# Cross-attention turns and context moved by half a unit in the self-attention loop of a two-layer decoder

## Chip, cores and metric

The kernel runs on one core of a Trainium2 chip. The metric is the time of one execution on the device in microseconds (us), median of several runs. The engines are named as the profile names them: PE (TensorE matmuls), PEld (its weight loads), DVE (VectorE), ACT (ScalarE), POOL (GpSimd), SP (SyncE). Each runs its own list of instructions in the order in which it was written, and waits on semaphores that the others raise.

## What is computed

A decoder of two layers on x of shape (2, 512, 128), each layer with self-attention, cross-attention to a context of 77 rows, and a mixture of experts. The change lies where the second layer's self-attention and its cross-attention run beside each other:

```python
x = x + _L1_attn_ref(_layernorm(x), w_q, w_k, w_v, w_o)          # 16 heads of 64, causal
x = x + _L1_xattn_ref(_layernorm(x), ctx_1024, Wq, bq, Wk, bk, Wv, bv, Wo, bo)

def _L1_xattn_ref(x, ctx, ...):                                   # 16 heads of 8
    scores = einsum('bhsd,bhnd->bhsn', Q, K) / SCALE              # 77 scores a row
    topk_scores, topk_indices = top_k(scores, 32)                 # the 32 largest
    w = softmax(topk_scores)
    context = einsum('bhsk,bhskd->bhsd', w, V[topk_indices])
    return context @ Wo.T + bo
```

## The kernel before

Tokens stand in eight tiles of 128 rows. **Self-attention** runs over 32 pairs of heads j, 8 for each block of 256 rows. A step of the loop is a *unit* U (0 to 47). In the blocks k = 0 and 2 a pair is one unit; in the blocks 1 and 3 it is two, one for each 128 rows, so that there the pair's values are summed at every second unit. In unit U the engines do, in this order:

- PE: `scores(U+2)` (`cat_mem` matmuls and one by `later_t`), sometimes `project_qk` and `project_v` of a later pair (`xt_hi`, `wT_hi`), `turn(U)` (six to eight transposes at L2183 of the divided exponentials `pr`, of which a part lies in `w_mem`, into banks 4 and 5), then at some units `values` (`prT` by `v_all`, x28 matmuls where a row block is long).
- ACT: `evac_qk` (L1539), `exps(U+2)` (L1555), `evac_pt(U)` (L1562, the copy of what `turn` wrote).
- DVE: `row_max(U+2)` (L1101), `row_inv(U+1)` (L1107), at some units `evac_cat` (L1113, the copy of what `values` wrote).
- POOL: `divide(U+1)` (L687).

`turn(U)` also waits for `evac_qk`, because `project_qk` writes bank 4 as `turn` does.

**Cross-attention** is cut into 16 *pieces* n (256 rows by four heads). Each has steps r in consecutive units: pieces 0 to 3 have r = 0 to 3 in the units 12 to 27; pieces 4 to 9 have r = 0 to 2 in the units 29 to 46. In a piece's own steps PE computes its scores (matmuls `kh,qc`), DVE picks the 32 largest of every row in four rounds of eight (MAX8 at L1155, MATCH_REPLACE8 at L1165; from piece 4 on two rounds stand in step 2, with `evac_cat` between them at even units), POOL runs `shift`. What belongs to piece n-1 runs one piece later, in the steps of piece n:

- POOL in step 0: `gone` (L716), then `divide(U+1)`, then `pick` (L723), which finishes the weights.
- PE: `weights_x(n-1, 0)` and `weights_x(n-1, 1)` (the turn of the weights of 128 rows each: four transposes at L2245, `ex_mem`), and `context(n-1)` (8 matmuls `vh,sel_mem`, 16 in the trace).
- ACT: `weights_T(n-1, 0)` and `(n-1, 1)` (L1604, the copies of the two turns), `evac_cx` (L1598, the copy of the context).

All of it, and every block's output projection (`project_out`, at the units 9, 25, 33), norm and query turns (`norm_two` and `queries`, at the units 10, 26, 34, 39, 47 and 11, 27, 35) and cross-attention output (`context_T`, `project_context`, at the units 36 and 44, 37 and 45) share **PSUM bank 7**. Each writer of the bank waits first for the copy of what the writer before left there; in the code this is the tuple `seven`. From unit 47 on the pieces are driven by other loops.

Of the kernel before, what the change touches and what calls it, by code (L numbers as in the profile page):

```python
# [109 lines left out]
def decoder(nc, x_in, ctx_in, a0_wq, a0_bq, a0_wk, a0_bk, a0_wv, a0_bv, x0_wq, x0_bq, x0_wk, x0_bk, x0_wv,  # L110
# [5 lines left out]
    with ExitStack() as held:  # L116
# [1290 lines left out]
        def _(act):  # L1407
# [22 lines left out]
            for b in range(B):  # L1430
                act.wait_ge(neg_max_ready, b + 1)
                for i in range(TB):
                    n = S - P * i
# [144 lines left out]
            def scores(n, t, bank):  # L1578
                act.wait_ge(half_ps, 2 * n + t + 1)
                if n >= 2:  # L1580
                    act.wait_ge(gone_ready, n - 1)
                    act.wait_ge(dif_ready, n - 1)
                act.activation(sc[n % 2][:, t, :, :].rearrange("p h n -> p (h n)"), ps[:, bank, 0:4 * NC], ACT.Copy)\
                   .then_inc(half_ready, 1)
# [9 lines left out]
            def evac_cx(n, bank):  # L1594
                act.wait_ge(cx_ps, n + 1)
                if n >= 8:
                    act.wait_ge(cn_ready, 2 * (n // 4 - 1))
                act.activation(cx[:, n // 4 % 2, n % 4, :], ps[:, bank, 0:8 * (DX + 1)], ACT.Copy).then_inc(cx_ready, 1)  # L1598

            def weights_T(n, t, bank):  # L1600
                act.wait_ge(pkT_ps, 2 * n + t + 1)
                if n >= 1:
                    act.wait_ge(cx_ps, n)
                act.activation(pkT[t][:, :, :], tiles(bank)[0:NC], ACT.Copy).then_inc(pkT_ready, 1)  # L1604
# [14 lines left out]
            for U in range(NU):  # L1619
                n, r = piece_of(U)  # L1620
                spare = ps[:, 7, 0:2 * P]
                for j in range(3, 4 * NP):
                    if U == FIRST[j] - 3:
                        evac_qk(j, 4)
                        if j in (NP + 2, 2 * NP + 2):
                            tokens_high(j // NP + 1)
                for j in range(2, 4 * NP, 2):
                    if U == FIRST[j] - 1:
                        evac_v(j, 6)
                for k in range(3):  # L1630
                    if U == STAGE[k + 1] + 3:
                        evac_qc(k, spare)
                if U == 12:
                    scores(0, 1, 7)
                if U == 13:
                    scores(1, 1, 7)
                if U == 28:
                    scores(4, 0, 7)
                if r == 0 and n + 1 in EARLY:
                    scores(n + 1, 0, 7)  # L1640
                if r == 2 and n >= 1:
                    weights_T(n - 1, 1, 7)
                if U + 2 < NU:
                    exps(U + 2)
                evac_pt(U)
                if U == 4:
                    norm_T(7)
                if U == 11:
                    scores(0, 0, 7)
                if U == 12:  # L1650
                    scores(1, 0, 7)
                if U == 28:
                    scores(4, 1, 7)
                if r == 0 and n + 1 in EARLY:
                    scores(n + 1, 1, 7)
                if r == 1 and n >= 1:
                    weights_T(n - 1, 0, 7)
                if r == 2 and n >= 1:
                    evac_cx(n - 1, 7)
                if r == 2:  # L1660
                    weights_x(n)
                for k in range(3):
                    if U == STAGE[k + 1] + 2:
                        norm_two(k, qnT_ps, qnT_ready, spare)
                for k in range(2):
                    if U == OUT[k]:
                        evac_cn(k, spare)
                    if U == OUT[k] + 3:
                        norm_two(k, gnT_ps, gnT_ready, spare)
# [121 lines left out]
        def _(pe):  # L1791
# [438 lines left out]
            def scores_x(n, t, bank, *free):  # L2230
                k = n // 4
                for signal, count in free:
                    pe.wait_ge(signal, count)
                pe.wait_ge(qc_ready, k + 1)
                at = 2 * P * (k % 2) + t * P
                mm(ps[:, bank, 0:4 * NC], qc[:, at:at + P], kh[:, k // 2, 4 * (n % 4):4 * (n % 4) + 4, :])\
                    .then_inc(half_ps, 1)
                return ((half_ready, 2 * n + t + 1),)

            def weights_x(n, t, bank, *free):  # L2240
                for signal, count in free:
                    pe.wait_ge(signal, count)
                pe.wait_ge(pk_ready, n + 1)
                for h in range(4):
                    last = pe.transpose(tiles(bank)[0:NC, h, :], pk[n % 2][:, t, h, :], ident[:, :])  # L2245
                last.then_inc(pkT_ps, 1)
                return ((pkT_ready, 2 * n + t + 1),)

            def context(n, bank, *free):
                for signal, count in free:  # L2250
                    pe.wait_ge(signal, count)
                pe.wait_ge(pkT_ready, 2 * n + 2)
                for t in range(2):
                    for h in range(4):
                        at = (4 * t + h) * (DX + 1)
                        last = mm(ps[:, bank, at:at + DX + 1], pkT[t][:, h, :], vh[:, n // 8, 4 * (n % 4) + h, :])
                last.then_inc(cx_ps, 1)
                return ((cx_ready, n + 1),)
# [35 lines left out]
            for U in range(NU):  # L2294
                n, r = piece_of(U)
                if U + 2 < NU:
                    scores(U + 2)
                for j in range(3, 4 * NP):
                    if U == FIRST[j] - 3:
                        if U:  # L2300
                            pe.wait_ge(ptc_ready, U)
                        project_qk(j, 4)
                        taken = j + 1
                for k in range(3):
                    if U == STAGE[k + 1] + 3:
                        seven = queries(k, spare, *seven)
                for j in range(2, 4 * NP, 2):
                    if U == FIRST[j] - 1:
                        project_v(j, 6, weighted)
                        projected = j // 2 + 1  # L2310
                if U == 12:
                    seven = scores_x(0, 1, 7, *seven)
                if U == 13:
                    seven = scores_x(1, 1, 7, *seven)
                if U == 28:
                    seven = scores_x(4, 0, 7, *seven)
                if r == 0 and n + 1 in EARLY:
                    seven = scores_x(n + 1, 0, 7, *seven)
                if r == 2 and n >= 1:
                    seven = weights_x(n - 1, 1, 7, *seven)  # L2320
                turn(U, taken)
                for j in range(1, 4 * NP):
                    if U == FIRST[j]:
                        values(j - 1, projected)
                        weighted = j
                if U == 4:
                    for signal, count in seven:
                        pe.wait_ge(signal, count)
                    norm_T(7)
                    seven = ((xnT_ready, 8),)  # L2330
                if U == 11:
                    seven = scores_x(0, 0, 7, *seven)
                if U == 12:
                    seven = scores_x(1, 0, 7, *seven)
                if U == 28:
                    seven = scores_x(4, 1, 7, *seven)
                if r == 0 and n + 1 in EARLY:
                    seven = scores_x(n + 1, 1, 7, *seven)
                if r == 1 and n >= 1:
                    seven = weights_x(n - 1, 0, 7, *seven)  # L2340
                if r == 2 and n >= 1:
                    seven = context(n - 1, 7, *seven)
                for k in range(3):
                    if U == STAGE[k + 1] + 1:
                        seven = project_out(k, spare, *seven)
                    if U == STAGE[k + 1] + 2:
                        seven = norm_two(k, qn_ready, qnT_ps, qnT_ready, spare, *seven)
                for k in range(2):
                    if U == OUT[k]:
                        seven = context_T(k, spare, *seven)  # L2350
                    if U == OUT[k] + 1:
                        seven = project_context(k, spare, *seven)
                    if U == OUT[k] + 3:
                        seven = norm_two(k, gn_ready, gnT_ps, gnT_ready, spare, *seven)
# [252 lines left out]
```

## Time and profile before

| | us |
|---|---|
| median of 3 runs | 621.08 (619.82 to 621.29) |
| the profiled execution | 621.08, of which its span is 619.3 |
| PE busy | 542.8 (88%) |
| DVE busy | 409.9 (66%) |
| ACT busy | 294.3 (48%) |
| POOL busy | 223.5 (36%) |

The span runs from the first instruction to the last; 1.8 us lie around it. The mean clock granted to TensorE over the span was 0.964 of full speed. The self-attention loop with the pieces in it runs from some 200 to 420 us. The view of busy time by stage tells which engine has no idle time left there, the timeline tells the order and the gaps: a row's bracket holds the idle time of the engine ahead of it and what ended that.

### The profile page before, as it was taken

To read this page: it belongs to the slowest core of one execution; us is meant where nothing else is said; L and a number is where in the kernel's file an instruction comes from. 1 tells how busy PE (TensorE), PEld (TensorE's weight loads), DVE (VectorE), ACT (ScalarE), POOL (GpSimd) and SP (SyncE) were. 2 spreads that over 40 slices of the span, in tenths; PEclk is the share of its full clock that TensorE was granted. 3 is DMA by queue.
4 is the path that set the end of the run, shared out by engine and by line. 5 is a ranking of instruction groups with operands and counts; after the bars stand their busy time and mean duration, and the time that the engine had idled before them with its cause. 6 is when DMAs were issued, how large, how long until landed. Compare 5 with 4: busy or idle time off the path is not lost.

```text
span 619.3 us, 12159 instructions
## 1 busy us (share of the span) xinstructions
PE 542.8 (88%) x3982; PEld 425.0 (69%) x3982; DVE 409.9 (66%) x2225; ACT 294.3 (48%) x726; POOL 223.5 (36%) x227
## 2 busy tenths in 40 slices
PE   4888679997899899989998889968799988999997
PEld 2565347875667566768667656657577877989997
DVE  3566765533544598776697998876768889534643
ACT  2342314324775576663763645545575555222221
POOL 4016830002433464562552655542623432420000
PEclk9997989998999999998999979889899999789999
DMA  4500102404000000000000000003600000000000
GB/s 132 177 1 14 45 20 68 130 25 153 2 2 1 0 2 2 2 1 1 2 2 1 2 3 2 1 1 103 190 11 11 13 19 19 22 23 1 26 1 10
DMA packets 23050, 19.17 MB, mean 31 GB/s; under 512 B 2048, under 2 KB 18508, under 8 KB 22989
## 3 DMA queue, kind: packets, MB, share of 16 engines
q1 hardware_dynamic: 22477, 17.36, 9.2%
q0 software_dynamic: 512, 1.05, 0.6%
q8 instruction: 33, 0.54, 0.4%
q14 instruction: 28, 0.23, 0.1%
HBM read 15.38 MB, written 3.01 MB: 30 GB/s over the span
## 4 chain that ended last, share of the span: by engine, by line
PE 60%; DVE 23%; ACT 10%; issue 4%; POOL 1%; another core or an unknown queue 1%; DMA 1%; DVEq 0%; ACTq 0%
PE ps L1793 51%; DVE wk L1165 6%; DVE top L1155 4%; PE ps L2183 3%; DVE nmax L1101 3%; ACT prT L1562 2%; DVE sel_mem L994 2%; ACT w_mem L1555 2%; PE ps L2245 1%; ACT pr L1555 1%; ACT w_lo L1681 1%; DVE xn L1128 1%; PE ps L2366 1%; DVE sel_mem L1289 1%; PE ps L1805 1%
## 5 line engine op out<-in xcount | busy, mean ns | idle before, releaser
L1165 DVE MATCH_REPLACE8 wk<-top,wk 128x77 f32<-128x77 f32 x384 | 80.6, 225 | 0.8 <-issue 0.8
L1101 DVE TENSOR_REDUCE nmax<-ps 128x2 f32<-128x256 f32 (+1 forms) x64 | 51.2, 821 | 41.3 <-PE ps L1793 39.5
L687 POOL TENSOR_TENSOR w_mem<-w_mem,rinv 128x256 f32<-128x256 f32 (+3 forms) x44 | 53.3, 1223 | 52.7 <-DVE rinv L1107 52.2
L1289 DVE TENSOR_TENSOR sel_mem<-gr,ps 128x512 f32<-128x512 f32 x47 | 32.3, 687 | 53.5 <-ACT gr L1736 52.6
L1155 DVE MAX8 top<-wk 128x8 f32<-128x77 f32 x384 | 58.3, 225 | 2.1 <-issue 0.9
L1736 ACT ACTIVATE gr<-ps 128x512 f32<-128x512 f32 x47 | 28.1, 598 | 61.2 <-PE ps L1793 61.2
L1793 PE MATMUL ps<-cat_mem 64*128 64x512 f32 (+7 forms) x272 | 54.4, 480 | 1.5 <-ACT cat_mem L1539 1.5
L716 POOL TENSOR_SCALAR wk<-wk 128x616 f32<-128x616 f32 x16 | 28.1, 1755 | 59.4 <-DVEq L1169 59.2
L1555 ACT ACTIVATE w_mem<-ps,nmax 128x128 f32<-128x128 f32 (+3 forms) x88 | 44.5, 519 | 10.0 <-DVE nmax L1101 9.9
L1793 PE MATMUL ps<-prT,cat_mem 128*64 128x128 f32 x640 | 44.2, 287 | 0.0
L611 POOL TENSOR_TENSOR rstd<-var_eps,minus_half 128x4 f32<-128x4 f32 x8 | 8.2, 1026 | 97.8 <-DVE var_eps L831 97.7
L1562 ACT ACTIVATE prT<-ps 128x768 f32<-128x768 f32 (+1 forms) x48 | 42.6, 887 | 0.8 <-PE ps L2183 0.7
L1539 ACT ACTIVATE cat_mem<-ps 128x512 f32<-128x512 f32 x32 | 19.1, 598 | 45.3 <-PE ps L1793 45.3
L1793 PEld LDWEIGHTS ps<-prT,cat_mem 128*64 128x64 f32 x640 | 36.5, 143 | 5.9 <-issue 4.8
L1793 PE MATMUL ps<-later,ident 128*128 128x512 bf16 (+1 forms) x141 | 38.6, 402 | 1.8 <-ACT sel_mem L1604 0.7
L687 POOL TENSOR_TENSOR pr<-pr,rinv 128x768 f32<-128x768 f32 (+3 forms) x20 | 26.7, 1343 | 30.9 <-DVE rinv L1107 30.8
L2183 PE MATMUL ps<-ident,w_mem 128*128 128x128 f32 x212 | 29.6, 280 | 7.5 <-issue 4.0
L1793 PE MATMUL ps<-x_hi,w_hi 128*128 128x256 f32 x128 | 35.6, 311 | 0.3 <-issue 0.3
L1793 PE MATMUL ps<-fd,sel_mem 128*128 128x128 f32 x256 | 34.7, 279 | 1.0 <-DVE sel_mem L1289 1.0
L1793 PEld LDWEIGHTS ps<-fd,sel_mem 128*128 128x128 f32 x256 | 31.9, 195 | 1.6 <-DVE sel_mem L1289 1.6
L1793 PEld LDWEIGHTS ps<-vh,sel_mem 77*128 77x128 f32 x256 | 31.1, 199 | 2.4 <-issue 2.3
L1793 PE MATMUL ps<-x_hi,w_lo 128*128 128x256 f32 x128 | 32.6, 286 | 0.0
(346 smaller groups left out, 1369.0 us busy)
## 6 DMA issues: line engine op xcount, KB each, us to landing
w_mem<-in_L_ffn_W_dram SPq DMA_DIRECT2D x12, 256.0 KB, 3.1
f_mem<-in_L_ffn_Wg_dram SPq DMA_DIRECT2D x8, 256.0 KB, 2.7
f_mem<-in_L_ffn_Wu_dram SPq DMA_DIRECT2D x8, 256.0 KB, 3.0
f_mem<-in_L_ffn_Wd_dram SPq DMA_DIRECT2D x8, 256.0 KB, 3.6
sel_mem<-in_L_ffn_W_dram SPq DMA_DIRECT2D x4, 256.0 KB, 4.0
xs_dram<-zero SPq DMA_DIRECT2D x1, 960.0 KB, 6.1
ys_dram<-f_mem SPq DMA_DIRECT2D x15, 64.0 KB, 1.5
xs<-xs_dram SPq DMA_DIRECT2D x3, 256.0 KB, 3.1
```

The costliest lines, as they stand in the source:

```text
L687: pool.tensor_tensor(pr[s][:, :, at:at + n], pr[s][:, :, at:at + n], rinv[:, i % 8, :].unsqueeze(2).to_broadcast([P, 2, n]), ALU.mult)\
L716: pool.tensor_scalar(wk[q][:, :, :, :], wk[q][:, :, :, :], NEG, None, ALU.is_le)\
L1101: dve.tensor_reduce(nmax[:, i % 8, :], ps[:, 2 * s:2 * s + 2, at:at + (c + 1) * P], X, ALU.max, negate=True).then_inc(nmax_ready, 1)
L1155: dve.max(top[q][:, t, h, 8 * r:8 * r + 8], src[:, t, h, :]).then_inc(top_step, 1)
L1165: dve.match_replace(wk[q][:, t, h, :], top[q][:, t, h, 8 * r:8 * r + 8], src[:, t, h, :], GONE).then_inc(top_step, 1)
L1289: dve.tensor_tensor(hg[s][:, :], gr[s][:, :], ps[:, 2 * s + 1, :], ALU.mult)\
L1539: act.activation(qk_place(j), ps[:, bank, :].rearrange("p (w n) -> p w n", w=2), ACT.Copy)\
L1555: act.activation(pr[U % 3][:, h, at:at + (c + 1) * P], ps[:, 2 * s + h, at:at + (c + 1) * P], ACT.Exp, bias=nmax[:, i % 8, h:h + 1], accum ...
L1562: act.activation(prT[U % 3][:, :, 0:n], ps[:, 4:6, 0:n], ACT.Copy).then_inc(ptc_ready, 1)
L1736: act.activation(gr[j % 2][:, :], ps[:, 2 * (j % 2), :], ACT.Relu).then_inc(gr_ready, 1)
L1793: return pe.matmul(dst, lhsT, rhs, start=start, stop=stop, skip_group_check=shared)
L2183: last = pe.transpose(tiles(4 + h)[:, k, :], pr[U % 3][:, h, k * P:(k + 1) * P], ident[:, :])
```

## The change

In the steps 1 and 2 of the pieces, on PE and on ACT, three operations change places around `turn(U)` on PE, and around `exps(U+2)` and `evac_pt(U)` on ACT:

| operation of piece n-1 | before | now |
|---|---|---|
| `weights_x` / `weights_T` (n-1, 0) | step 1, behind the unit's turn and values | step 1, ahead of the unit's turn |
| `weights_x` / `weights_T` (n-1, 1) | step 2, ahead of the turn | step 1, behind the turn and values |
| `context` / `evac_cx` (n-1) | step 2, behind the turn and values | step 2, ahead of the turn |

The operations themselves, their number and all of DVE, POOL and SP stay the same. Nine pairs of steps are touched: units 17/18, 21/22, 25/26 (pieces 1 to 3) and 30/31, 33/34, 36/37, 39/40, 42/43, 45/46 (pieces 4 to 9).

```diff
@@ ACT
                 if r == 0 and n + 1 in EARLY:
                     scores(n + 1, 0, 7)
+                if r == 1 and n >= 1:
+                    weights_T(n - 1, 0, 7)
                 if r == 2 and n >= 1:
-                    weights_T(n - 1, 1, 7)
+                    evac_cx(n - 1, 7)
                 if U + 2 < NU:
                     exps(U + 2)
                 evac_pt(U)
...
                 if r == 1 and n >= 1:
-                    weights_T(n - 1, 0, 7)
-                if r == 2 and n >= 1:
-                    evac_cx(n - 1, 7)
+                    weights_T(n - 1, 1, 7)
                 if r == 2:
                     weights_x(n)
@@ PE
+                if r == 1 and n >= 1:
+                    seven = weights_x(n - 1, 0, 7, *seven)
                 if r == 2 and n >= 1:
-                    seven = weights_x(n - 1, 1, 7, *seven)
+                    seven = context(n - 1, 7, *seven)
                 turn(U, taken)
...
                 if r == 1 and n >= 1:
-                    seven = weights_x(n - 1, 0, 7, *seven)
-                if r == 2 and n >= 1:
-                    seven = context(n - 1, 7, *seven)
+                    seven = weights_x(n - 1, 1, 7, *seven)
```

On PE at the units 17 and 18 (a minus is the order before, a plus the new one; L2183 is `turn`, L2245 `weights_x`, `vh,sel_mem` the context, `prT,cat_mem` values, `cat_mem` and `later_t` the scores of a later unit):

```order
+L2245 MATMUL ps<-ident,ex_mem 77x128 x4
 L2183 MATMUL ps<-ident,pr 128x128 x8
 L2245 MATMUL ps<-ident,ex_mem 77x128 x4
 L1793 MATMUL ps<-cat_mem 128x384 x2
 L1793 MATMUL ps<-later_t,ident 128x128 x2
-L2245 MATMUL ps<-ident,ex_mem 77x128 x4
-L2183 MATMUL ps<-ident,w_mem 128x128 x6
-L1793 MATMUL ps<-prT,cat_mem 64x128 x14
-L1793 MATMUL ps<-vh,sel_mem 128x9 x8
+L1793 MATMUL ps<-vh,sel_mem 128x9 x8
+L2183 MATMUL ps<-ident,w_mem 128x128 x6
+L1793 MATMUL ps<-prT,cat_mem 64x128 x14
```

One turn of weights now stands ahead of unit 17's turn, the other behind it, and the context stands ahead of unit 18's turn and values.

On ACT at the units 45 and 46 (L1604 are the copies of the weights, L1555 the exponentials of unit 47, L1562 the copies of the turns of the units 45 and 46, L1598 the copy of the context):

```order
-L1555 ACTIVATE pr,rsum<-ps,nmax 128x512 x2
-L1562 ACTIVATE prT<-ps 128x1024
-L1604 ACTIVATE sel_mem<-ps 77x512 x2
-L1562 ACTIVATE prT<-ps 128x2x384
-L1598 ACTIVATE sel_mem<-ps 128x72
+L1604 ACTIVATE sel_mem<-ps 77x512
+L1555 ACTIVATE pr,rsum<-ps,nmax 128x512 x2
+L1562 ACTIVATE prT<-ps 128x1024
+L1604 ACTIVATE sel_mem<-ps 77x512
+L1598 ACTIVATE sel_mem<-ps 128x72
+L1562 ACTIVATE prT<-ps 128x2x384
```

The first copy now stands ahead of the exponentials, the second where the first stood, and the copy of the context ahead of unit 46's copy of its turn.

## Rows read from the trace of the kernel before

**Rows 1.** The page's busy times: us, share of the span, instructions.

```profile
PE 542.8 (88%) x3982; PEld 425.0 (69%) x3982; DVE 409.9 (66%) x2225; ACT 294.3 (48%) x726; POOL 223.5 (36%) x227
```

**Rows 2.** Waits of PE, 228 to 420 us: total us, times, longest.

```profile
PE ps L1793 <- ACT sel_mem L1604: 6.8, 4, 2.9
...
PE ps L2219 <- ACT sel_mem L1604: 1.9, 1, 1.9
```

**Rows 3.** Busy us by stretch: length, engines, granted clock, DMA share, GB/s.

```profile
355.00:360.00 5.00, 3.80 (x19) 2.25 (x19) 4.66 (x38) 1.57 (x3) 0.00 (x0) 0.69 0.01 2
360.00:365.00 5.00, 5.00 (x38) 3.97 (x37) 4.93 (x31) 2.35 (x6) 4.15 (x3) 0.63 0.02 5
```

**Rows 4.** Timeline of PE, units 17 to 19: start, us, instruction, [idle before].

```profile
234.08 1.06 PE L2183 MATMUL ps<-ident,pr 128*128 128x128 f32 x8 [0.73 <-issue]
234.99 0.60 PE L2245 MATMUL ps<-ident,ex_mem 128*77 128x128 f32 x4
...
237.27 0.82 PE L2183 MATMUL ps<-ident,w_mem 128*128 128x128 f32 x6
...
241.58 1.13 PE L1793 MATMUL ps<-cat_mem 64*128 64x512 f32 x4
```

**Rows 5.** Timeline of PE, the turns of the units 21 and 22.

```profile
253.46 1.06 PE L2183 MATMUL ps<-ident,w_mem 128*128 128x128 f32 x8 [0.73 <-issue]
...
257.58 0.85 PE L2183 MATMUL ps<-ident,w_mem 128*128 128x128 f32 x6 [0.30 <-issue]
```

**Rows 6.** Timelines of PE, ACT and POOL, unit 33.

```profile
323.56 1.06 PE L2183 MATMUL ps<-ident,w_mem 128*128 128x128 f32 x8 [0.73 <-issue]
...
327.07 3.84 PE L1793 MATMUL ps<-woT,sel_mem 128*128 128x128 f32 x32 [2.00 <-ACT sel_mem L1604]
...
324.18 0.69 ACT L1555 ACTIVATE pr<-ps,nmax 128x512 f32<-128x512 f32 x1 [0.72 <-DVE nmax L1101]
...
325.52 1.02 ACT L1562 ACTIVATE prT<-ps 128x1024 f32<-128x1024 f32 x1
326.42 0.59 ACT L1604 ACTIVATE sel_mem<-ps 77x512 f32<-77x512 f32 x1
...
322.48 1.49 POOL L723 TENSOR_TENSOR ex_mem<-ex_mem,wk 128x616 f32<-128x616 f32 x1
```

**Rows 7.** Timelines of PE, POOL and DVE, units 42 and 43.

```profile
384.04 0.85 PE L2183 MATMUL ps<-ident,w_mem 128*128 128x128 f32 x6 [0.85 <-ACT prT L1562]
...
383.45 1.49 POOL L723 TENSOR_TENSOR ex_mem<-ex_mem,wk 128x616 f32<-128x616 f32 x1
...
388.47 1.22 DVE L1101 TENSOR_REDUCE nmax<-ps 128x2 f32<-128x1024 f32 x1
```

**Rows 8.** Timelines of PE, POOL and DVE, units 36 and 37.

```profile
349.09 1.04 PE L1793 MATMUL ps<-later,ident 128*128 128x512 bf16 x4 [0.69 <-ACT sel_mem L1604]
...
344.69 1.49 POOL L723 TENSOR_TENSOR ex_mem<-ex_mem,wk 128x616 f32<-128x616 f32 x1
...
352.04 1.21 DVE L1101 TENSOR_REDUCE nmax<-ps 128x2 f32<-128x1024 f32 x1
```

**Rows 9.** Timeline of DVE at the units 31, 40 and 46.

```profile
315.45 0.42 DVE L1113 COPY sel_mem<-ps 128x256 f32<-128x256 f32 x1
...
373.13 0.96 DVE L1101 TENSOR_REDUCE nmax<-ps 128x2 f32<-128x768 f32 x1 [2.07 <-PE ps L1793]
376.85 0.42 DVE L1113 COPY sel_mem<-ps 128x256 f32<-128x256 f32 x1
...
412.53 0.42 DVE L1113 COPY sel_mem<-ps 128x256 f32<-128x256 f32 x1 [0.88 <-PE ps L1793]
```

**Rows 10.** Timeline of PE: the contexts of the units 31, 40 and 46.

```profile
314.42 1.95 PE L1793 MATMUL ps<-vh,sel_mem 77*128 77x9 f32 x16
...
375.81 1.95 PE L1793 MATMUL ps<-vh,sel_mem 77*128 77x9 f32 x16
...
412.41 1.95 PE L1793 MATMUL ps<-vh,sel_mem 77*128 77x9 f32 x16
```

## The prediction

> **What bounds the kernel now.** I read the page first: PE is busy 88% of the span, DVE 66%, and no other engine over half [rows 1]. But the change touches only the self-attention loop, so the question is who sets the pace there. The busy times by stretch of 5 us answer it: in the second half of the loop DVE has hardly an idle moment (4.66 and 4.93 of 5 us) while PE is idle 1.2 us in one of the two stretches [rows 3]. In the first half it is PE that runs on and DVE that waits. From piece 4 on the two hand the lead to and fro: DVE cannot take a unit's maximum before PE has written its scores, nor copy a pair's values before PE has summed them.
>
> Next, the waits. PE waits for ACT's copies of the turned weights (L1604) 6.8 us in four places and 1.9 us in a fifth [rows 2], 8.7 us in all: these are the places where something else wants bank 7 right behind a turn of weights. A second kind of gap is 0.73 us ahead of some turns [rows 4, 5]: the turn waits until ACT has emptied bank 4 of what `project_qk` left there. So there are holes on PE, and the change puts work into some. The reader should see in the timeline of each touched pair of steps which engine would be last after the move.
>
> **The change, part by part.** Nothing is added or removed, so every term is a shift. Three rules can be read from rows.
>
> (a) A turn of weights takes 0.5 to 0.6 us of PE [rows 4]. Put into a 0.73 us gap it is free, and its old place is saved.
>
> (b) The first weights' turn now needs `pick` before the unit's own turn can go. POOL runs `pick` behind `divide` of this very unit, 1.49 us long. Where PE comes to the turn before `pick` ends, PE stalls, and behind it in line are the unit's turn, values, and the scores for which DVE waits. ACT stalls as well: its copy of the weights now stands ahead of `exps`.
>
> (c) The second copy now stands behind first copy, exponentials and `evac_pt`: 0.59 + 2 x 0.69 + 1.02 + 0.59 = 3.6 us of ACT for a wide unit [rows 6]. Before, the copy for which bank 7 waited stood behind exponentials and `evac_pt` only. Whoever wants bank 7 right after step 1 therefore waits one copy (0.6 us) longer than before; the wait of rows 2 does not go, it grows.
>
> Now the nine places, with times of this trace.
>
> *Unit 17/18.* PE is free at 233.35 (234.08 less 0.73); the weights' turn fills the gap, the unit's turn stays at 234.08. ACT's row of 3.6 us starts at 234.0, when it has done `evac_qk`, and ends at 237.6. The context, now ahead of unit 18's turn, can start only then, while the turn started at 237.27 [rows 4]. What follows up to the scores at 241.58 is as long as before: **+0.35**.
>
> *Unit 21/22.* The same row of 3.6 us from about 253.4 ends at 257.0, and the context starts there, where PE before sat waiting until 257.58 for bank 4 [rows 5]. The context covers that wait: **-0.55**.
>
> *Unit 25/26.* `project_out` wants bank 7 behind step 1: +0.6 by (c). In unit 26 the weights' turn with the 0.30 us gap behind it goes, as in unit 22, -0.9: **-0.3**.
>
> *Unit 30/31.* No gap on PE to fill. In unit 31 the context stands ahead of the values, so these end at 314.42 + 1.95 = 316.37 instead of 314.42 [rows 10]. DVE copies values there between its rounds, at 315.45, with no idle time ahead [rows 9]; it now waits until 316.4: **+0.95**, and DVE sets the pace from there on.
>
> *Unit 33/34.* `pick` ends at 322.48 + 1.49 = 323.97, later than PE wants to go on (the gap ahead of the turn begins at 323.56 - 0.73 = 322.83). Weights' turn until 324.6, then ACT's 3.6 us until 328.2: `project_out` starts at 328.25 instead of 327.07 [rows 6]: **+1.2**. DVE waits for `project_out` to add it to x.
>
> *Unit 36/37.* `pick` ends at 344.69 + 1.49 = 346.18; weights' turn to 346.8, ACT's row (narrower by some 0.2) to 350.4. The matmuls behind it in bank 7 begin near 350.5 instead of 349.09, so the scores that DVE takes at 352.04 come some 1.4 later; DVE was free for them a few tenths before it took them [rows 8]: **+1.1**.
>
> *Unit 39/40.* `pick` is early. `norm_two` waits in bank 7, +0.6 to 0.85 by (c); DVE is idle 2.07 us ahead of the maximum at 373.13, so it takes this delay whole. In unit 40 the context (1.95) goes ahead of the values, less the weights' turn that left (0.6): values end near 375.81 + 0.8 + 1.35 = 377.95, DVE's copy was at 376.85 [rows 9, 10]. **+1.2**.
>
> *Unit 42/43.* `pick` ends at 383.45 + 1.49 = 384.94, weights' turn to 385.5; the turn that started at 384.04 starts then. Everything to the next scores is as long as before, so DVE's maximum moves from 388.47 by the same 1.45 [rows 7]: **+1.45**.
>
> *Unit 45/46.* `project_context` is where the longest wait of rows 2 stands, 2.9 us. It stays: its end is set by DVE's maximum, ACT's exponentials and a copy, and the extra copy now lies in idle time, +0.1. In unit 46 the context goes ahead of the values (1.95 less some 0.8 for the weights' turn, which ran at the low clock): values end at 413.6, DVE's copy was at 412.53 after 0.88 us of waiting [rows 9, 10]: **+1.1**.
>
> Sum: 0.35 - 0.55 - 0.3 + 0.95 + 1.2 + 1.1 + 1.2 + 1.45 + 1.1 = **+6.5 us**. Behind the loop nothing is tied to the wall clock: the expert loops follow PE and DVE, so a delay at unit 47 passes to the end. ACT's `evac_cx` ahead of `exps` delays the exponentials of step 2 by up to 1.9 us; I cost it at nothing, because their reader, the turn a unit and a half later, has that time, covered by the scores and projections. If that cover is gone it costs at most 1 us a piece at the even units. The profiled execution took 621.08, the median itself, so the forecast is 621.08 + 6.5 = **627.6 us**.
>
> Bounds of the terms. Low end: every later term is absorbed by time that PE has to spare elsewhere, and only -0.55 and -0.3 and a few tenths stay: 620.5. High end: each of the six later terms is larger by up to 0.5 and the delayed exponentials cost 1 to 2 us: 632.
>
> **Rivals.**
>
> *Faster: the waits of rows 2 go.* The first weights' turn is earlier, so its copy is long done when bank 7 is wanted; if the second turn's copy came just as early, up to 8.7 us would go: 612.4. Against it: in all five places ACT still has exponentials and `evac_pt` to do ahead of the second copy. A milder form, gap filling as at unit 22 in most places and `pick` early enough, gives -0.5 x 6 = -3: 618.
>
> *No change: DVE alone sets the pace from piece 4 on.* DVE's list is the same. If its waits stayed as they are, PE's new stalls would cost nothing, and the first three terms sum to -0.5: 620.6. Against it: at 373.13 and 412.53 DVE does wait for PE [rows 9], and at the others PE comes just in time.
>
> *Other: TensorE's clock.* In 355 to 365 us the granted clock is 0.69 and 0.63 [rows 3]: 3.1 + 3.7 = 6.8 us at the low level (1.2 GHz), behind a stretch in which PE was idle at intervals. At half clock the same work takes twice as long, so these 6.8 us hold 3.4 us of loss as far as PE sets the pace. One such dip less gives -3.4 on top of the sum, 624.2; one more gives +3.4, 631.0. The stalls that I expect ahead of `pick` speak for more.
>
> The Trainium skill ("TensorE: Matmul & The Clock Gate", section "A second HAM failure mode: psum-queue depth-cycling") says that short idle times of PE between groups of matmuls that cycle through PSUM can bring the clock down again and again. By that rule filling the 0.73 us gaps would be worth more than the gaps, and the new stalls would cost more than themselves. The low clock of rows 3 agrees with it; no row shows how much idle time it takes.
>
> **How the numbers follow.** Sum as worked out, delayed at most of the later places, 623 to 632: 0.70, of which the likeliest is 627.6. Delayed with a further dip of the clock, or the exponentials late as well, above 632: 0.08. No change: 0.09. Faster by gap filling or by waits that go: 0.13. A measurement of this kernel can tell about 0.3% (1.9 us) from no change. Faster 0.13, same 0.09, slower 0.78. The range reaches down to the no-change case: 620.0 to 632.0.
>
> **What would show it.** In the trace after: PE's wait for L1604 about as large as before or larger, now with `context` among the waiters at unit 18; a wait of weights' turns for POOL's `pick` at the units 33, 36 and 42; DVE's waits ahead of its copies of values (L1113) longer by about 1 us at the units 31, 40 and 46; the first scores behind unit 22 earlier by half a microsecond. I am wrong if DVE's waits in 300 to 420 us do not grow, if PE never waits for `pick`, or if the low-clock stretches move by more than the sum.

## The result, and the profile after

| | before | after |
|---|---|---|
| median of 4 runs, us | 620.77 (619.82 to 621.29) | 636.47 (634.91 to 637.93) |
| ratio, with its 95% interval | 1 | 1.025 (1.0213 to 1.0288) |
| profiled execution, us | 621.08 | 638.95 |
| its span, us, and mean granted clock | 619.3, 0.964 | 637.2, 0.941 |

The changed kernel is 15.7 us slower. The forecast was 627.6, in a range that ended at 632.0: right in sign, less than half in size, and outside the range.

The page's busy times, to be held against [rows 1]:

```profile
PE 553.6 (87%) x3982; PEld 436.7 (69%) x3982; DVE 412.4 (65%) x2225; ACT 294.5 (46%) x726; POOL 223.0 (35%) x227
```

The number of instructions is the same on every engine, yet PE is busy 10.8 us longer, and the mean granted clock of the two executions fell from 0.964 to 0.941. The waits of PE from 225 to 430 us, and those of DVE ahead of its copies of values, in the changed kernel (us in total, times, longest):

```profile
PE ps L1793 <- ACT sel_mem L1604: 7.3, 5, 2.4
PE ps L2245 <- POOL ex_mem L723: 6.1, 3, 2.4
...
PE ps L2219 <- ACT sel_mem L1604: 2.1, 1, 2.1
...
DVE sel_mem L1113 <- PE ps L1793: 20.3, 8, 3.9
```

The same views of the kernel before have L1604 as in [rows 2], nothing for L723, and for DVE's copies:

```profile
DVE sel_mem L1113 <- PE ps L1793: 6.8, 4, 2.8
```

PE waits for ACT's copies of the weights 9.4 us instead of 8.7, with the context of unit 18 as a new waiter. It waits 6.1 us for POOL's `pick`, which is new. DVE waits for values 13.5 us more; its waits for PE taken together grow from 34.5 to 46.3 us. PE's timeline in the changed kernel, at the units 17/18, 33, 36 and 40 (start, us, instruction, [idle before]), answers to [rows 4, 6, 8, 10]:

```profile
229.39 0.63 PE L2245 MATMUL ps<-ident,ex_mem 128*77 128x128 f32 x4
230.25 1.06 PE L2183 MATMUL ps<-ident,pr 128*128 128x128 f32 x8 [0.23 <-issue]
...
233.52 2.42 PE L1793 MATMUL ps<-vh,sel_mem 77*128 77x9 f32 x16 [0.71 <-ACT sel_mem L1604]
235.79 1.52 PE L2183 MATMUL ps<-ident,w_mem 128*128 128x128 f32 x6
237.24 3.26 PE L1793 MATMUL ps<-prT,cat_mem 128*64 128x128 f32 x28
...
322.34 0.63 PE L2245 MATMUL ps<-ident,ex_mem 128*77 128x128 f32 x4 [1.27 <-POOL ex_mem L723]
...
326.38 4.80 PE L1793 MATMUL ps<-woT,sel_mem 128*128 128x128 f32 x26 [2.06 <-ACT sel_mem L1604]
...
347.27 0.97 PE L2245 MATMUL ps<-ident,ex_mem 128*77 128x128 f32 x4 [2.38 <-POOL ex_mem L723]
...
375.68 0.44 PE L2219 MATMUL ps<-ident,xn 128*128 128x128 f32 x2 [2.06 <-ACT sel_mem L1604]
...
377.01 2.50 PE L1793 MATMUL ps<-vh,sel_mem 77*128 77x9 f32 x16
...
380.81 3.26 PE L1793 MATMUL ps<-prT,cat_mem 128*64 128x128 f32 x28
```

Here `woT` marks `project_out` and L2219 `norm_two`. The weights' turn of unit 17 does fill the gap of 0.73 us that stood ahead of that turn (0.23 us is left). But behind the context the turn of unit 18 takes 1.52 us where it took 0.82 [rows 4], and values 3.26 us. DVE's copies of values at the units 31, 40 and 46, which answer to [rows 9], have become:

```profile
313.67 0.42 DVE L1113 COPY sel_mem<-ps 128x256 f32<-128x256 f32 x1 [0.42 <-PE ps L1793]
...
384.11 0.42 DVE L1113 COPY sel_mem<-ps 128x256 f32<-128x256 f32 x1 [3.10 <-PE ps L1793]
...
426.15 0.42 DVE L1113 COPY sel_mem<-ps 128x256 f32<-128x256 f32 x1 [3.86 <-PE ps L1793]
```

Last the clock, in stretches of 100 us, third number from the end (to be held against the same rows of the kernel before, which come second):

```profile
230.00:330.00 100.00, 89.72 (x728) 70.00 (x728) 72.11 (x478) 60.26 (x165) 48.69 (x41) 0.93 0.01 2
330.00:430.00 100.00, 81.21 (x583) 62.07 (x582) 79.29 (x493) 45.25 (x101) 42.93 (x30) 0.86 0.00 1
```

```profile
230.00:330.00 100.00, 89.98 (x760) 68.53 (x757) 75.33 (x496) 61.65 (x168) 51.83 (x43) 0.98 0.01 2
330.00:430.00 100.00, 86.64 (x692) 66.17 (x690) 85.42 (x541) 51.55 (x116) 46.59 (x32) 0.93 0.03 9
```

**Splitting a time in two.** Every run lists its span and its mean granted clock. Span times clock is what the span would be if all its work ran at the high level of 2.4 GHz, as far as PE sets the pace: call it the *order part*. The rest, span times (1 - clock), is what the low level of 1.2 GHz may have taken: the *clock part*. The time is the two plus 1.8 us. Single runs of the kernel before scatter from 590.8 to 597.0 in the order part and from 20.2 to 34.4 in the clock part, so the table has medians, each column's own, and they add up only roughly. Runs more than 1.5% above the fastest of their kernel in the same set, the slow state, are left out of it. The ratio is to the kernel before in runs on the same chip. The experiments ran on three chips, and the kernel before differs between these sets by less than 1 us in its order part but by 3 us in its clock part: medians of 619.6 us with a clock part of 24.2 (the sets of `e1`, `e2`, `e3`, `e6`), 622.9 with 27.3 (`e4`, `e5`, `e7`, `e8`) and 620.8 with 25.3 (`e9`, `e10`, `e11`). Across sets the ratio is the safer comparison.

| kernel | us | runs | clock part | order part | ratio (95%) |
|---|---|---|---|---|---|
| before | 620.9 | 42 | 25.3 | 593.7 | |
| changed | 637.1 | 12 | 34.3 | 601.1 | 1.025 (1.0213 to 1.0288) |
| first turn alone (`e1_first_only`) | 611.9 | 4 | 22.0 | 588.4 | 0.9894 (0.983 to 0.9958) |
| first turn alone, not in pieces 5, 6, 8 (`e6_first_where_free`) | 614.8 | 8 | 22.7 | 590.5 | 0.993 (0.9895 to 0.9964) |
| change left out in pieces 5, 6, 8 (`e2_not_late_picks`) | 627.1 | 3 | 30.0 | 594.8 | 1.0185 (1.0105 to 1.0266) |
| change with filler (`e3_filler`) | 631.2 | 4 | 27.0 | 601.9 | 1.0227 (1.0148 to 1.0306) |
| both turns, context as before (`e4_context_back`) | 626.1 | 8 | 28.4 | 596.7 | 1.0054 (1.0004 to 1.0104) |
| second turn and context (`e5_second_context`) | 642.9 | 4 | 33.4 | 607.8 | 1.0315 (1.0244 to 1.0385) |
| context behind the turn (`e7_context_between`) | 633.6 | 4 | 35.0 | 596.9 | 1.0178 (1.012 to 1.0236) |
| second turn only where bank 7 has no next user (`e10_second_no_user`) | 619.7 | 9 | 27.8 | 590.2 | 0.9949 (0.99 to 0.9997) |
| second turn only where it has (`e11_second_user`) | 625.7 | 10 | 28.4 | 596.4 | 1.0067 (1.0016 to 1.0118) |
| first turn alone, filler (`e9_first_filler`) | 616.4 | 4 | 24.3 | 590.2 | 0.9892 (0.9791 to 0.9993) |
| first turn, change in piece 2, filler (`e8_first_and_fill`) | 614.8 | 4 | 23.9 | 589.4 | 0.9891 (0.9832 to 0.995) |

So the change costs 601.1 - 593.7 = 7.4 us of order and 34.3 - 25.3 = 9.0 us of clock. The split is not exact: among the changed kernel's own runs the order part is lower by 0.4 us for each us that the clock part is higher, and its run with the smallest clock part, 25.8, has an order part of 603.3. An estimate from that is 7 to 10 us of order and 6 to 9 of clock. The forecast's sum of +6.5 was the first of these two; the second stood in it as a rival only.

### The profile page after: what moved, and what is told of

Its sections match the earlier page's. It is cut to its first block, busy times and chain, and to the rows that moved or that the text cites. A ratio compares the mean times of both kernels' runs of the same rounds, so it can differ in the third digit from the quotient of the medians.

```text
span 637.2 us, 12159 instructions
## 1 busy us (share of the span) xinstructions
PE 553.6 (87%) x3982; PEld 436.7 (69%) x3982; DVE 412.4 (65%) x2225; ACT 294.5 (46%) x726; POOL 223.0 (35%) x227
## 4 chain that ended last, share of the span: by engine, by line
PE 62%; DVE 20%; ACT 9%; issue 4%; POOL 3%; DMA 0%; DVEq 0%; ACTq 0%; POOLq 0%
PE ps L1793 52%; DVE wk L1165 4%; PE ps L2183 4%; DVE top L1155 3%; DVE nmax L1101 2%; ACT prT L1562 2%; PE ps L2366 2%; ACT w_mem L1555 2%; PE ps L2245 1%; DVE sel_mem L994 1%; ACT pr L1555 1%; DVE bn L825 1%; DVE xn L1128 1%; DVE xn L838 1%; POOL w_mem L687 1%
## 5 line engine op out<-in xcount | busy, mean ns | idle before, releaser
L1793 PE MATMUL ps<-prT,cat_mem 128*64 128x128 f32 x640 | 53.1, 326 | 0.0
L1555 ACT ACTIVATE w_mem<-ps,nmax 128x128 f32<-128x128 f32 (+3 forms) x88 | 44.4, 519 | 11.9 <-DVE nmax L1101 11.9
L1793 PEld LDWEIGHTS ps<-prT,cat_mem 128*64 128x64 f32 x640 | 44.4, 166 | 6.6 <-issue 5.6
L1562 ACT ACTIVATE prT<-ps 128x768 f32<-128x768 f32 (+1 forms) x48 | 42.6, 888 | 3.9 <-PE ps L2183 3.9
L1793 PE MATMUL ps<-later,ident 128*128 128x512 bf16 (+1 forms) x141 | 36.9, 387 | 2.6 <-ACT sc L1583 1.3
L1113 DVE COPY sel_mem<-ps 128x256 f32<-128x256 f32 x32 | 13.4, 419 | 35.5 <-PE ps L1793 35.2
L2183 PE MATMUL ps<-ident,w_mem 128*128 128x128 f32 x212 | 32.4, 296 | 4.5 <-issue 2.2
L1793 PE MATMUL ps<-vh,sel_mem 77*128 77x9 f32 x256 | 32.9, 265 | 3.5 <-issue 2.3
L1793 PEld LDWEIGHTS ps<-vh,sel_mem 77*128 77x128 f32 x256 | 32.8, 207 | 4.0 <-issue 2.5
```

Of the source, the lines that this page charges most:

```text
L1555: act.activation(pr[U % 3][:, h, at:at + (c + 1) * P], ps[:, 2 * s + h, at:at + (c + 1) * P], ACT.Exp, bias=nmax[:, i % 8, h:h + 1], accum ...
L1562: act.activation(prT[U % 3][:, :, 0:n], ps[:, 4:6, 0:n], ACT.Copy).then_inc(ptc_ready, 1)
L1793: return pe.matmul(dst, lhsT, rhs, start=start, stop=stop, skip_group_check=shared)
L2183: last = pe.transpose(tiles(4 + h)[:, k, :], pr[U % 3][:, h, k * P:(k + 1) * P], ident[:, :])
```

## The experiments

All kernels have the lines of the changed kernel with three tables of pieces in place of `n >= 1`. On PE (and in the same way on ACT) they read

```diff
+                if r == 1 and n in FIRST_EARLY: seven = weights_x(n - 1, 0, 7, *seven)
+                if r == 2 and n >= 1 and n not in SECOND_EARLY: seven = weights_x(n - 1, 1, 7, *seven)
+                if r == 2 and n in CONTEXT_EARLY: seven = context(n - 1, 7, *seven)
                 turn(U, taken)
...
+                if r == 1 and n >= 1 and n not in FIRST_EARLY: seven = weights_x(n - 1, 0, 7, *seven)
+                if r == 1 and n in SECOND_EARLY: seven = weights_x(n - 1, 1, 7, *seven)
+                if r == 2 and n >= 1 and n not in CONTEXT_EARLY: seven = context(n - 1, 7, *seven)
```

With all three tables 1 to 9 this is the changed kernel, with all three empty the kernel before.

### The first weights' turn alone

```diff
+FIRST_EARLY, SECOND_EARLY = (1, 2, 3, 4, 5, 6, 7, 8, 9), ()
+CONTEXT_EARLY = ()
```

> Only the first weights' turn and its copy move ahead of the unit's turn, in all nine places; the second turn and the context stay where they were before the change. Theory A (what costs is PE and ACT waiting for pick at the units 33, 36 and 42, and TensorE's clock falling behind these waits): slower than before by 3 to 7 us, 624 to 628, with the pick waits of 1.3, 2.4 and 2.4 us still in the trace. Theory B (what costs is the second copy behind exponentials and evac_pt, and the context ahead of the values): these are gone, and so are the 8.7 us for which bank 7 was waited for; 614 to 619.

Measured 611.9 us, ratio 0.9894 (0.983 to 0.9958): faster than the kernel before, and better than either theory had it. Its waits of PE from 225 to 430 us have 1.7 us for `pick` and hardly anything for L1604. At unit 33, PE's timeline:

```profile
318.85 3.81 PE L1793 MATMUL ps<-woT,sel_mem 128*128 128x128 f32 x32
...
323.56 0.61 PE L2245 MATMUL ps<-ident,ex_mem 128*77 128x128 f32 x4
```

`project_out` no longer waits: only one turn stands ahead of it in bank 7, and its copy was made before the exponentials. The waits of [rows 2] are gone, and the second turn stands in unit 34 again. Theory A expected the waits for `pick` to stay (1.3, 2.4 and 2.4 us). They all but went, to 1.7 us in all, since PE has other work for most of the time until `pick` ends. So that the first turn depends on `pick` does not by itself cost anything here; what a real wait for it costs, this run cannot tell.

### The change left out where `pick` is late

```diff
+FIRST_EARLY, SECOND_EARLY = (1, 2, 3, 4, 7, 9), (1, 2, 3, 4, 7, 9)
+CONTEXT_EARLY = (1, 2, 3, 4, 7, 9)
```

> The whole change at pieces 1, 2, 3, 4, 7 and 9, and the order of before at pieces 5, 6 and 8, where pick is late. Theory A: the three places hold most of the 15.7 us (by the two traces 2.9, 3.1 and 4.4 us), so 624 to 627. Theory B: the cost is spread over all nine places, 630 to 632.

Measured 627.1 us (three runs, 622.6 to 630.5), ratio 1.0185, at the upper end of theory A's range and with a wide scatter. The order part is 594.8: of the changed kernel's 7.4 us of order 6.3 are gone, so nearly all of it hangs on the three pieces 5, 6 and 8 (on all three moves in them, not on `pick` alone). PE never waits for L723 in the trace, yet the clock part is 30.0, and L1604 still has 9.3 us. Units 17 and 18 have the order of the changed kernel here, and the same waits; PE's timeline:

```profile
234.04 1.92 PE L1793 MATMUL ps<-vh,sel_mem 77*128 77x9 f32 x16 [0.71 <-ACT sel_mem L1604]
235.82 0.85 PE L2183 MATMUL ps<-ident,w_mem 128*128 128x128 f32 x6
236.60 1.75 PE L1793 MATMUL ps<-prT,cat_mem 128*64 128x128 f32 x28
238.28 1.13 PE L1793 MATMUL ps<-cat_mem 64*128 64x512 f32 x4
```

From the start of the context to the next scores it is 4.2 us here and 6.9 us in the changed kernel (233.52 to 240.42): the difference is the low clock, not the order.

### Filler in place of the wait for `pick`

The changed kernel, with six matmuls that write nothing of use into bank 7 ahead of the first weights' turn, in the pieces 5, 6 and 8:

```diff
+                if r == 1 and n in (5, 6, 8):
+                    for signal, count in seven:
+                        pe.wait_ge(signal, count)
+                    keep_busy(7, 6)
                 if r == 1 and n in FIRST_EARLY: seven = weights_x(n - 1, 0, 7, *seven)
```

> The changed kernel with six idle matmuls of 512 columns (1.3 us at the full clock) on PE while it waits for pick in the pieces 5, 6 and 8. If the low clock behind these waits holds a large part of the loss: mean granted clock back from 0.945 to some 0.955 or more and 629 to 633. If the clock is incidental and the order alone costs: 636 or a little more.

Measured 631.2 us, inside the range expected if the clock is part of the loss. The order part stays (601.1 to 601.9), the clock part goes from 34.3 to 27.0, where the kernel before had 24.2 in the same set. In time that is 5.9 us. The ratios alone don't separate the two kernels: 1.0227 has an interval of 1.0148 to 1.0306, which holds the changed kernel's 1.025. At unit 36, where the changed kernel sat idle for 2.38 us, its PE does this:

```profile
344.74 1.47 PE L1793 MATMUL ps<-later,ident 128*128 128x512 bf16 x6 [1.57 <-ACT sc L1583]
346.04 0.60 PE L2245 MATMUL ps<-ident,ex_mem 128*77 128x128 f32 x4
346.48 0.82 PE L2183 MATMUL ps<-ident,w_mem 128*128 128x128 f32 x6
347.23 1.75 PE L1793 MATMUL ps<-prT,cat_mem 128*64 128x128 f32 x28
...
388.54 1.47 PE L1793 MATMUL ps<-later,ident 128*128 128x512 bf16 x6 [1.75 <-ACT sc L1583]
```

The last row is the filler of unit 42. The turn of unit 36 takes 0.82 us and values 1.75, where they took 1.48 and 2.41 in the changed kernel. So idle time of PE at these three places costs clock, and matmuls of no use in a part of it give back some 6 us. That is more than `e2_not_late_picks` gives back in clock (34.3 to 30.0), where the three waits are gone altogether, so the share of the 9.0 us that hangs on them is not known better than 4 to 7. Single traces don't sort it either: the changed kernel's trace is at the low level at unit 18, ahead of any filler, and the trace with filler is not.

The brackets show something else. Ahead of the filler PE still waits 1.57 us at unit 36 and 1.75 at unit 42, for L1583, ACT's copy of the new piece's scores, which stood in bank 7. So of the 2.38 and 2.40 us that the changed kernel's profile puts down to `pick` only some 0.8 and 0.65 us are due to `pick` alone; a wait for two things is put down to the one that came last.

### The first turn alone, without the pieces 5, 6 and 8

```diff
+FIRST_EARLY, SECOND_EARLY = (1, 2, 3, 4, 7, 9), ()
+CONTEXT_EARLY = ()
```

> Only the first weights' turn and its copy move, and only in the pieces 1, 2, 3, 4, 7 and 9, where pick is early. Both theories: the 0.73 us gaps at the units 17, 21, 25 and 39 are filled and the waits for the first copy at the units 25, 39 and 45 go, 1.2 + 1.9 of them on the chain: 2 to 4 us faster than before, 617 to 619. If instead the early copy delays the exponentials and these set the pace, no gain: 621.

Measured 614.8 us, a little faster than expected and 2.9 us slower than with the first turn early everywhere (8 runs against 4, with overlapping intervals of the ratio; 2.1 us of it is order part). So where `pick` is late the move seems to be worth something too. That this comes from having left the later place, and not from filling a gap, is argued and not shown.

### Both turns as changed, the context as before

```diff
+FIRST_EARLY, SECOND_EARLY = (1, 2, 3, 4, 5, 6, 7, 8, 9), (1, 2, 3, 4, 5, 6, 7, 8, 9)
+CONTEXT_EARLY = ()
```

> The changed kernel with the context and its copy back behind turn and values in all nine places; both weights' turns stay in step 1. Split each time into span times mean clock (what the order alone takes; before 594, changed 601, first turn alone moved 588) and the rest (what the low clock takes; 25, 34, 22). Theory C (the context ahead of the values is what costs: DVE's copy of the values comes up to 2 us late, and PE's next work with it): the order part falls to 590 to 595 and the clock part to some 25, 616 to 622. Theory S (the second copy behind exponentials and evac_pt costs, as bank 7's next user waits for it): order part 598 or more, 625 to 634.

Measured 626.1 us, in the range of theory S (the second turn costs), though its order part, 596.7, is 1.3 us under what was written. From the first turn alone to this kernel the second turn adds 596.7 - 588.4 = 8.3 us of order and 28.4 - 22.0 = 6.4 of clock, of which some 3 us may be the difference between the two sets. From here to the changed kernel the context adds 4.4 and 5.9. Its waits of PE, and of DVE for values:

```profile
PE ps L1793 <- ACT sel_mem L1604: 6.6, 4, 2.4
PE ps L2245 <- POOL ex_mem L723: 5.5, 3, 2.3
...
DVE sel_mem L1113 <- PE ps L1793: 8.1, 4, 4.0
```

L1604 is back, and `pick` is waited for 5.5 us, not 1.7: PE again reaches the first turn early, with nothing left to do.

### The second turn and the context, the first turn as before

```diff
+FIRST_EARLY, SECOND_EARLY = (), (1, 2, 3, 4, 5, 6, 7, 8, 9)
+CONTEXT_EARLY = (1, 2, 3, 4, 5, 6, 7, 8, 9)
```

> The changed kernel with the first weights' turn and its copy back behind the unit's turn, so that no turn waits for pick; second turn right behind it, context early. Theory P (the wait for pick holds much of the loss): 620 to 628. Theory C plus S: bank 7's users now wait for two copies in a row, 634 to 642, order part 602 or more.

Measured 642.9 us, just above the range of the theories C and S together. With no early first turn, and so no wait for `pick` at all, the kernel is slower than the changed one: a large loss does not need that wait. The run doesn't show that the wait is free, as it brings waits of its own. The two turns now stand one behind the other in one bank:

```profile
PE ps L2245 <- ACT sel_mem L1604: 13.3, 9, 2.9
```

### The context between the turn and the values

As the one before last, with the context of step 2 one place earlier on PE and its copy left where it was:

```diff
                 turn(U, taken)
+                if r == 2 and n >= 1 and n not in CONTEXT_EARLY: seven = context(n - 1, 7, *seven)
                 for j in range(1, 4 * NP):
```

> Both weights' turns in step 1 as changed, the context behind the unit's turn but still ahead of the values, its copy where it was before the change. Theory C, in the form that it is the values and DVE's copy of them that come late: near the changed kernel, 630 to 637. If it is the turn, and ACT's exponentials behind the early copy of the context: near the kernel with the context back, 616 to 622.

Measured 633.6 us, 7.5 above that kernel and near the changed one. The order part did not grow (596.7 to 596.9); the clock part did, from 28.4 to 35.0. DVE's waits for values are 14.6 us instead of 8.1. So two thirds of what the context adds in the changed kernel (7.5 of 11.0 us) comes as soon as the values stand behind it, and nearly all of that is clock. The rest, with 4.2 us of order part, comes with the context ahead of the turn or its copy ahead of the exponentials; no run here separates these two.

### The second turn, by whether bank 7 has a next user

In the pieces 3, 5, 6, 7 and 9 something else wants bank 7 right behind step 1 (`project_out`, `norm_two`, `context_T` and the like); in 1, 2, 4 and 8 nothing does. The first turn is early everywhere, the context as before:

```diff
-FIRST_EARLY, SECOND_EARLY = (1, 2, 3, 4, 5, 6, 7, 8, 9), (1, 2, 4, 8)
+FIRST_EARLY, SECOND_EARLY = (1, 2, 3, 4, 5, 6, 7, 8, 9), (3, 5, 6, 7, 9)
```

> First weights' turn early everywhere; the second also in step 1, but only in the pieces 1, 2, 4 and 8, behind which nothing else wants bank 7 in the same unit; context as before the change. Theory S (the second turn costs because the next user of bank 7 waits for its copy, which stands behind exponentials and evac_pt): close to the first turn alone (611.9), 611 to 615, order part 588 to 590. If the second turn costs everywhere, by the hole that it leaves in step 2: a good third of the 15 us between 611.9 and 626.9, 617 or more.

> The counterpart: the second turn in step 1 in the pieces 3, 5, 6, 7 and 9, behind which project_out, context_T, norm_two or project_context wants bank 7; context as before. Theory S: nearly all of the 15 us, 623 to 628, order part 595 to 598, clock part near 29, and PE's wait for L1604 back at 8 to 9 us. Otherwise 616 to 621.

Without users (minus line): 619.7 us, the order part 590.2 close to what was written, but a clock part of 27.8, so that the time is 5 us above the range. With users (plus line): 625.7 us, as written. Against the first turn alone the order part grows by 1.8 us without and by 8.0 us with users. The waits of PE with users:

```profile
PE ps L1793 <- ACT sel_mem L1604: 6.6, 4, 2.4
PE ps L2245 <- POOL ex_mem L723: 4.5, 3, 2.3
...
PE ps L2219 <- ACT sel_mem L1604: 2.1, 1, 2.1
```

6.6 + 2.1 = 8.7 us for L1604, against some 8.0 us of order part: the second turn costs order by putting its copy, made behind the exponentials, ahead of the next user of the bank. The clock part is nearly the same in both (27.8 and 28.4), so it doesn't hang on these waits alone, and what makes it up here stays open.

### Trying to build on the first turn

The first turn alone, with four matmuls of filler in the pieces 5, 6 and 8:

```diff
+                    keep_busy(7, 4)
```

> First weights' turn early everywhere, with four idle matmuls (0.85 us at the full clock) ahead of it in the pieces 5, 6 and 8. If the clock part of the first turn alone (22 us) also comes from waits for pick: clock part 18 to 20 and 609 to 611. If these waits no longer bring the clock down there (in its trace PE waits for pick 1.7 us in all, against 6.1 in the changed kernel), nothing to win: 611 to 614.

Measured 616.4 us (614.5 to 619.5), above both ranges. Against the kernel before in its own set the ratio, 0.9892 (0.9791 to 0.9993), is that without filler, so neither a gain nor a loss is shown; there is hardly a wait for `pick` left to fill.

The same filler, and the whole change in piece 2, where the forecast and the traces had it a gain:

```diff
+FIRST_EARLY, SECOND_EARLY = (1, 2, 3, 4, 5, 6, 7, 8, 9), (2,)
+CONTEXT_EARLY = (2,)
```

> A candidate: first weights' turn early everywhere (611.9 alone), the whole change only at piece 2 (the units 21 and 22, where the changed traces gain 0.7 us over the first turn alone), and four idle matmuls ahead of the weights' turn in the pieces 5, 6 and 8. If both gains add: order part 588, clock part 20, 608 to 611. If the idle matmuls lengthen the path, as they may where pick is no longer late: 612 to 615.

Measured 614.8 us, in the second of the two ranges: the gains don't add. Its ratio, 0.9891, is that of the first turn alone; of the kernels with that ratio the first turn alone is the simplest.

## Why the prediction was right and wrong

**The step that failed** is the place of the clock: "One such dip less gives -3.4 on top of the sum, 624.2; one more gives +3.4, 631.0. The stalls that I expect ahead of `pick` speak for more." The text saw the sign and a cause, and left it out of the sum. The clock part grew by 9.0 us, 2.6 dips of 3.4. Had the sum taken a dip for each of the three new stalls ahead of `pick`, 3 x 3.4 = 10.2, it would have come to 637.8, against 636.47 measured; that this is so close is luck, as not all of the 9.0 us hangs on these stalls. That idle time of PE has such a price is supported by the filler: clock part 34.3 to 27.0, time 637.1 to 631.2, with the order part unchanged. The Trainium skill ("TensorE: Matmul & The Clock Gate", section "A second HAM failure mode: psum-queue depth-cycling"), which the prediction cited for stalls that cost more than themselves, agrees in kind with these 5.9 us.

**The order part** was forecast at +6.5 and measured at +7.4. The two profiled executions can be compared place by place. Between the turns of the units 16 and 47, in the kernel before and in the changed one (columns as in [rows 3]):

```profile
228.07:414.22 186.15, 165.29 (x1352) 124.94 (x1353) 153.28 (x984) 107.04 (x270) 96.30 (x73) 0.95 0.01 1
```

```profile
224.23:426.03 201.80, 175.60 (x1353) 135.21 (x1353) 153.03 (x972) 107.72 (x272) 96.06 (x73) 0.90 0.01 1
```

The stretch is 15.65 us longer. TensorE stood at the low level for 17.1 us of it before and for 41.0 after, and half of the difference, 12.0 us, is clock; 3.7 us are order. The same sum up to the turn behind each place, counted from the turn of unit 16:

| units | forecast | shift up to the turn of unit | this place |
|---|---|---|---|
| 17/18 | +0.35 | -0.2 at 20 | -0.2 |
| 21/22 | -0.55 | -1.0 at 24 | -0.8 |
| 25/26 | -0.3 | -1.8 at 28 | -0.9 |
| 30/31 | +0.95 | -2.3 at 32 | -0.5 |
| 33/34 | +1.2 | -1.3 at 35 | +1.0 |
| 36/37 | +1.1 | +2.1 at 38 | +3.4 |
| 39/40 | +1.2 | +2.1 at 41 | 0.0 |
| 42/43 | +1.45 | +3.3 at 44 | +1.3 |
| 45/46 | +1.1 | +3.7 at 47 | +0.4 |

Four terms, at 21/22, 33/34, 42/43 and, less so, 17/18, are near what they came to. The place at 36/37 cost three times its term, and 30/31 and 39/40 cost nothing in order, where 0.95 and 1.2 stood. This pair of executions has more clock and less order in its difference than the medians have. That the sum met the median is partly luck. (By its own figures ACT's row at unit 36 ends at 350.2, not 350.4, which makes that term smaller still.)

**(a)**, the gap filled: right. At unit 17 0.23 us is left of 0.73, at unit 21 0.30. The first scores behind unit 22 come 0.8 us earlier once the low level at unit 18 is taken out; with it they come 2.4 us later, counted from the turn of unit 16.

**(b)**, the stall ahead of `pick`: seen at the three places named, 6.1 us in all. But `pick` alone makes up only some 0.8 of 2.38 us at unit 36 and 0.65 of 2.40 at unit 42: for the rest PE would have waited for L1583, the copy of the new piece's scores in bank 7, which the prediction did not count. With the first turn alone PE has other work for most of that time, and with no early first turn the loss is larger still. What such idle time does cost is clock.

**(c)**, the second copy behind exponentials and `evac_pt`: right as a mechanism, and the largest part of the order loss: 8.0 us come with the second turn in the five pieces with a next user, and 8.3 with the second turn everywhere. Its size was put at 0.6 us a place against the kernel before. The real comparison is with what the first turn alone would have brought: it takes away the 8.7 us of L1604, and the second turn brings them back. Both halves were in the prediction, one as a rival ("the waits of rows 2 go", 612.4; the first turn alone came to 611.9, of which only 5.3 us of gain are order part, so that this match is partly luck) and one as rule (c), but not as the worth of two separate edits.

**The context ahead of the values**: right that DVE's copies at the units 40 and 46 come later, but DVE waits 3 us more for them instead of about 1; at unit 40 the context, the turn and the values take 2.50, 1.52 and 3.26 us, for the most part at the low level. At unit 31 it was 0.42 us instead of 0.95. The copy of the context ahead of the exponentials was costed at nothing; that stays open, with 4.2 us of order part, which it shares with the context's place ahead of the turn, as its upper bound.

**The rivals.** "No change" fell: DVE's waits for values grew threefold. "Faster" fell for the whole change and held for the first of its three moves. What would show it wrong was named rightly, with "if the low-clock stretches move by more than the sum": 9.0 against 6.5.

The chain from idle time to clock was tried at the three stalls ahead of `pick` only. For the clock part of the second turn without users, and for that of the context between turn and values, no run here tells what starts it.

## What to carry to other kernels

Cost a change of several moves as a ladder, one move at a time: here one move gained 9.0 us, the next lost 14.2 and the third 11.0 by the medians (by the ratios, which leave out the differences between chips, 7, 10 and 12), and the version with the first alone is about 1% faster than the kernel before. Where a change adds stalls of PE like the three here, of 1.3 to 2.4 us, in a loop whose clock already falls now and then, put a price for the clock into the sum itself, not beside it. Ask of every new wait what else the engine would have waited for at that place. And split each measured time into span times clock and the rest before explaining it.

## What the hardware did that was not expected

The same program does not fall to the low clock in the same places. The context of unit 18 has the same order and the same 0.71 us of waiting ahead of it in the changed kernel, in the one without the late pieces and in the one with filler, and takes 2.42, 1.92 and 1.92 us. Over twelve runs the mean clock of the changed kernel lay between 0.940 and 0.959, and its time between 630.9 and 639.0 us.

The context, 16 matmuls of nine columns, often ran at the low clock where it followed a wait of 2 us. At unit 40, behind a wait of some 2.07 us for L1604 and a unit's scores, it took 2.50, 3.39, 2.02 and 3.53 us in the four kernels with it ahead of the turn (changed, late pieces left out, filler, first turn as before), and at unit 46 3.08, 3.48, 2.38 and 3.58. With both turns early and the context behind the values, in spite of the same waits, it took 1.95 at both; with the context between turn and values 1.85 and 3.42.

The low level also stays through a stretch with no idle time in it. In the changed kernel (columns as in [rows 3]) PE was busy throughout the second stretch below, which has the low level alone:

```profile
375.00:380.00 5.00, 4.33 (x27) 3.62 (x28) 2.79 (x18) 1.46 (x5) 1.68 (x1) 0.81 0.00 0
380.00:385.00 5.00, 5.00 (x37) 3.84 (x35) 1.90 (x14) 2.31 (x6) 0.21 (x1) 0.50 0.00 0
385.00:390.00 5.00, 4.74 (x30) 2.63 (x26) 4.77 (x33) 2.21 (x5) 2.45 (x2) 1.00 0.00 0
```

DVE is busy 1.90 of 5 us in it: the delay reaches the other engine at once.
